# Mixture-of-experts block: scatter with add replaced by plain scatters to one row per rank, summed at the end

**Trace summary.** How to read it: one execution, slowest core, us unless ns; L and a number is a source line. 1 busy time by engine, 2 the same in 40 slices (tenths; PEclk the granted TensorE clock), 3 DMA queues, 4 the chain that set the end, 5 groups by cost and what they waited for, 6 DMA issues and landing times.

```text
span 1453.6 us, 38403 instructions
## 1 busy us (share of the span) xinstructions
PE 1024.8 (70%) x13505; PEld 942.3 (65%) x13506; DVE 728.2 (50%) x1468; ACT 690.4 (47%) x1434; POOL 655.2 (45%) x846
## 2 busy tenths in 40 slices
PE   6149999996711665868777778777877777777762
PEld 5048888885601555767767767767866776766762
DVE  2545665664699884344443343434344335454542
ACT  0665555553210335455545445444455445565651
POOL 2000011012000306666666666666666666666663
PEclk9569999999555557999999999998999998899997
DMA  9300000002210104343433233325233325464655
GB/s 231 111 1 6 7 6 7 7 6 75 98 54 0 52 0 118 79 118 65 95 82 79 44 82 79 81 45 114 47 82 87 70 42 147 104 162 101 162 135 161
DMA packets 69017, 110.51 MB, mean 76 GB/s; under 512 B 10243, under 2 KB 47141, under 8 KB 68358
## 3 DMA queue, kind: packets, MB, share of 16 engines
q0 software_dynamic: 34368, 38.26, 16.5%
q1 hardware_dynamic: 34630, 72.00, 16.0%
HBM read 82.01 MB, written 28.21 MB: 76 GB/s over the span
## 4 chain that ended last, share of the span: by engine, by line
issue 20%; POOL 19%; DMA 17%; POOLq 4%; DVE 2%; DVEq 0%; PE 0%
DMA ya_d<-part,put_at 16%; POOL xg L1060 9%; POOL ya_d L543 4%; POOL put_at L1066 3%; POOL get_at L1066 2%; DVE wall L1229 2%; POOLq L1056 1%; POOL yb_d L543 1%; POOLq L1066 1%; POOLq L1067 1%; POOLq L1005 1%; DMA xg<-xrow_d,get_at 0%; POOLq L998 0%; DMA ysum<-yb_d 0%; POOL kept_at L1066 0%
## 5 line engine op out<-in xcount | busy, mean ns | idle before, releaser
L1133 PE MATMUL ops<-w2h,hidh 128*128 128x192 f16 x1032 | 277.0, 268 | 156.5 <-DVE hidl L1249 156.2
L1123 PE MATMUL hps<-xT,w1h 128*128 128x128 f16 x2064 | 290.6, 222 | 24.5 <-DVE w1lb L1222 18.5
L1235 DVE TENSOR_SCALAR part<-ops,weight 128x192 f32<-128x192 f32 x172 | 71.9, 418 | 463.0 <-DMA ya_d<-part,put_at 266.7
L1133 PE MATMUL ops<-w2h,hidl 128*128 128x192 f16 x1032 | 276.6, 268 | 0.0
L1133 PE MATMUL ops<-w2l,hidh 128*128 128x192 f16 x1032 | 276.4, 268 | 0.0
L1060 POOL DMA_INDIRECT xg<-xrow_d,get_at x174 | 195.8, 1125 | 101.7 <-POOL get_at L1066 72.1
L1123 PE MATMUL hps<-xTb,w1lb 97*128 97x128 f16 x1032 | 231.9, 225 | 0.0
L1123 PE MATMUL hps<-xT,w1hr 128*128 128x128 f16 x1032 | 229.1, 222 | 0.0
L1123 PE MATMUL hps<-xT,w1l 128*128 128x128 f16 x1032 | 228.8, 222 | 0.0
L1197 ACT ACTIVATE hidh<-hps 128x512 f16<-128x512 f32 x344 | 169.9, 494 | 115.9 <-PE hps L1123 109.3
L1133 PEld LDWEIGHTS ops<-w2h,hidh 128*128 128x128 f16 x1032 | 110.1, 107 | 171.4 <-DVE hidl L1249 169.8
(11 more groups left out here) (207 smaller groups left out, 2199.9 us busy)
## 6 DMA issues: line engine op xcount, KB each, us to landing
raw<-in_W SPq DMA_DIRECT2D x33, 576.0 KB, 3.7
raw<-in_W SPq DMA_DIRECT2D x33, 384.0 KB, 3.1
raw1r<-in_W SPq DMA_DIRECT2D x66, 192.0 KB
xp<-in_xpT SPq DMA_DIRECT2D x9, 384.0 KB, 8.4
xg<-xrow_d,get_at POOLq DMA_INDIRECT x174
xrow_d<-xrow SPq DMA_DIRECT2D x1, 1904.0 KB, 6.0
yb_d<-zeros SPq DMA_DIRECT2D x1, 1728.0 KB, 9.5
attn_d<-ao SPq DMA_DIRECT2D x32, 51.0 KB
```

Of the source, the lines that this page charges most:

```text
L1123: mm = nc.tensor.matmul(o, w, x, start=(k == 0), stop=(k == len(terms) - 1))
L1133: mm = nc.tensor.matmul(ops[i][:, 0:D], a[i][:, col], w[par][:, wcol], start=(c == 0 and a is hidh and w is w2h), stop=(c == KM - 1 and a ...
L1235: nc.vector.tensor_scalar(part[i][:, :], ops[i][:, 0:D], weight[:, i:i + 1], 1.0 / WSCALE, ALU.mult, ALU.mult).then_inc(s_ev[i], 1)
```

**Starting point.**

| What | Value |
|---|---|
| median of 3 runs (lowest to highest) | 1454.65 us (1452.02 to 1455.02) |
| span of the profiled execution | 1453.6 us |
| busy: PE, DVE, ACT, POOL | 1024.8, 728.2, 690.4, 655.2 us |
| 900 to 1100 us: PE, DVE, ACT, POOL busy | 152.2, 77.8, 101.0, 134.2 us of 200 |
| granted clock of PE, 900 to 1100 us | 0.93 |
| 1440 to 1454 us (the end): DVE busy, DMA | 3.8 us, 299 GB/s |
| chain that ended last | issue 20%, POOL 19%, DMA 17% |

**Computes.**

```python
def ffn(x):                                    # D=192, M=768, G=4, E=8, KG=2, KE=4
    xf = x.reshape(-1, D)
    ggates, gidx = topk_gates(xf @ Wg + bg, KG)
    gw = einsum('nk,nkg->ng', ggates, one_hot(gidx, G))
    egates, eidx = topk_gates(einsum('nd,gde->nge', xf, We) + be, KE)
    ew = einsum('ngk,ngke->nge', egates, one_hot(eidx, E))
    combine = gw[:, :, None] * ew
    y = zeros_like(xf)
    for g in range(G):
        h = gelu(einsum('nd,edm->enm', xf, W1[g]) + b1[g][:, None, :])
        o = einsum('enm,emd->end', h, W2[g]) + b2[g][:, None, :]
        y = y + einsum('end,ne->nd', o, combine[:, g, :])
    return y
h = h + ffn(layernorm(h))
```

**Change tried.** The two tensors with add become one tensor `y_d` of 8 x 2,176 rows. Routing gives each token and expert a destination row, N x rank + token, where rank counts the token's eight experts. The gathered row carries it beside the gates (256 values a row instead of 224). The scatters have no add and are issued in the turn of their own granule. The lists of experts are packed one after another by granule, so that VectorE copies the row numbers of any turn with one index; GpSimd copies nothing. The `h` that was stored into `ya_d` stays in SBUF. The first four ranks are loaded during the loop, the last four at the end, and VectorE adds the eight into `h`.

```diff
 # route, VectorE
+            nc.vector.memset(second[:, :, 0], 0.0)
+            link(nc.vector.tensor_copy(second[:, :, 1], sel_g[:, :, 0, 0]))
+            link(nc.vector.tensor_tensor(second[:, :, 2], sel_g[:, :, 0, 0], sel_g[:, :, 0, 1], ALU.add))
+            link(nc.vector.tensor_tensor(second[:, :, 3], second[:, :, 2], sel_g[:, :, 0, 2], ALU.add))
+            link(nc.vector.tensor_scalar(second[:], second[:], float(KE), None, ALU.mult))
+            link(nc.vector.tensor_tensor(rank_e[:], rank_e[:], second[:].unsqueeze(3).broadcast_to(by_group), ALU.add))
...
+            nc.vector.scalar_tensor_tensor(out=xrow[:, :, D + GE:XROW], in0=rank_e[:].rearrange("p t g e -> p t (g e)"),
+                                           scalar=float(N), in1=token[:, :].unsqueeze(2).broadcast_to([P, NT, GE]),
+                                           op0=ALU.mult, op1=ALU.add).then_inc(s_row, 1)
             def keep_list(e, par):
+                first = dve.value_load(gran0[0:1, bass.ds(e, 1)], min_val=0, max_val=MAXG)
                 dve.wait_ge(s_lf, e + 1)
-                nc.vector.tensor_copy(codes[:, bass.ds(e * SLOTS, SLOTS)], bank[2 + par][:, 0:SLOTS]).then_inc(s_lev, 1)
+                dve.wait_ge(s_lev, e + 1)
+                nc.vector.tensor_copy(codes[:, bass.ds(first * 2, SLOTS)], bank[2 + par][:, 0:SLOTS]).then_inc(s_lev, 1)
 # experts, SyncE
+            def load_terms(ranks):
+                for r in ranks:
+                    sp.dma_start(ysum[:, r, :], term[r]).then_inc(s_y[r], 16)
+            with sp.Fori(0, FIRST_DONE // 2 + 1) as e_pair:
+                load_pair(e_pair)
+            first_done = sp.value_load(gran0[0:1, FIRST_DONE:FIRST_DONE + 1], min_val=1, max_val=MAXG)
+            for i in range(2):
+                sp.wait_ge(s_put[i], first_done * 16 + 16)
+            load_terms(range(KE))
+            with sp.Fori(FIRST_DONE // 2 + 1, GE // 2) as e_pair:
+                load_pair(e_pair)
...
+            load_terms(range(KE, TOP))
 # experts, GpSimd
-            def turn(n, new_rows):
...
+            def get(n):
+                pool.wait_ge(s_idx, n)
+                pool.wait_ge(s_xf, n)
+                pool.wait_ge(s_used, n)
                 pool.sem_inc(s_pool_turn, 1)
                 for i in range(2):
                     pool.indirect_dma_start(xrow[i][:, :], None, d["xrow"][:, :],
                                             bass.IndirectOffsetOnAxis(ap=get_at[:, i:i + 1], axis=0)).then_inc(s_get, 16)
+            def put(i, g):
+                pool.wait_ge(s_ev[i], g + 2)
+                pool.sem_inc(s_pool_turn, 1)
+                pool.indirect_dma_start(d["y"][:, :], bass.IndirectOffsetOnAxis(ap=put_at[i][:, :], axis=0),
+                                        part[i][:, :], None).then_inc(s_put[i], 16)
...
+            with pool.Fori(0, total) as g:
+                get(g + 2)
+                put(0, g)
+                put(1, g)
 # experts, VectorE
+            def choose(n):
+                nc.vector.tensor_copy(get_at[:, :], slots[:, bass.ds((n - 1) * 2, 2)]).then_inc(s_idx, 1)
             def evacuate(i, g):
                 dve.wait_ge(s_l2[i], g + 2)
-                dve.wait_ge(s_put[i], g * 16 + 48)
+                dve.wait_ge(s_put[i], g * 16 + 16)
+                nc.vector.tensor_copy(put_at[i][:, :], dest[:, i:i + 1])
...
                 evacuate(0, g)
                 take_weights(g + 2)
+                choose(g + 3)
...
                 evacuate(1, g)
...
+            for r in range(TOP):
+                dve.wait_ge(s_y[r], 16)
+                for k, (t0, t1) in enumerate(OUT_TILES):
+                    cols = slice(D * t0, D * t1)
+                    if r > 0:
+                        dve.wait_ge(s_sum, (r - 1) * len(OUT_TILES) + k + 1)
+                    nc.vector.tensor_tensor(flat[:, cols], flat[:, cols], ysum[:, r, cols],
+                                            ALU.add).then_inc(s_fin if r == TOP - 1 else s_sum, 1)
```

More of the change, by code:

```diff
@@ L28 @@
 IMG_TILES, TXT_TILES = S_IMG * B // P, S_TXT * B // P
-NPADDED = N + P
-XROW = D + GE
+NPADDED = N + 2 * P
+XROW = D + 2 * GE
+TOP = KG * KE
 SLOTS = 18
@@ L36 @@
 SG = P // B
+MAXG = N * KG * KE // GRAN + GE
+FIRST_DONE = GE - E
+LIST = 2 * (MAXG + 2 * SPAN) + SLOTS
 def build(nc, io):
@@ L50, in build @@
                  xrow=dram("xrow_d", [NPADDED, XROW]), b1s=dram("b1s_d", [2, GE, M], F16),
-                 y=[dram("ya_d", [NPADDED, D]), dram("yb_d", [NPADDED, D])])
+                 y=dram("y_d", [TOP * N + 2 * P, D]))
         ident = sb("ident", [P, P])
@@ L54, in build @@
         h = sb("h", [P, NT, D])
-        slots = sb("slots", [P, GE * SLOTS], I32)
+        slots = sb("slots", [P, LIST], I32)
         n_gran = sb("n_gran", [1, GE], I32)
@@ L64, in build @@
                sb("raw2", [P, KM * D])]
-        part = [sb(f"part{i}", [P, D]) for i in range(2)]
-        put_at = [sb(f"put_at{i}", [P, 1], I32) for i in range(2)]
         s_raw = [ctx.enter_context(nc.semaphore(f"raw_weights{i}_in")) for i in range(3)]
-        s_put = [ctx.enter_context(nc.semaphore(f"part{i}_added")) for i in range(2)]
-        early = raw, part, put_at, s_raw, s_put
+        early = raw, s_raw
         route(nc, io, ident, h, d, slots, tables, early)
-        experts(nc, io, ident16, d, slots, tables, early)
+        experts(nc, io, ident16, h, d, slots, tables, early)
 def front(nc, io, ident, ident16, h0, d):
@@ L538, in load_raw @@
         sp.dma_start(raw[2][:, :], io["W2"][bass.ds(e, 1), :, :].rearrange("o p n -> (o p) n")).then_inc(s_raw[2], 16)
-def put_part(pool, d, i, part, put_at, s_put):
-    pool.indirect_dma_start(d["y"][i][:, :], bass.IndirectOffsetOnAxis(ap=put_at[i][:, :], axis=0),
-                            part[i][:, :], None, compute_op=ALU.add).then_inc(s_put[i], 16)
 def route(nc, io, ident, h, d, slots, tables, early):
     n_gran, gran0, spans = tables
-    raw, part, put_at, s_raw, s_put = early
+    raw, s_raw = early
     ctx = ExitStack()
@@ L578, in route @@
         xTr = sb("x2Tr", [DR, NT, P])
-        zeros = sb("zeros", [P, NPADDED // P * D])
+        pads = sb("pads", [P, 2, XROW])
+        pad_put = sb("pad_put", [P, 2, GE], I32)
+        token = sb("token", [P, NT])
+        sel_g, sel_e = sb("sel_g", [P, NT, 1, G]), sb("sel_e", [P, NT, G, E])
+        second = sb("second", [P, NT, G])
         gl = sb("gl", [P, NT, 1, G])
@@ L604, in route @@
         rhs_e = sb("rhs_e", [P, 2, NT, SLOTS], F16)
[L605 to L608, removed]
+        codes = sb("codes", [P, LIST])
+        pos_code = sb("pos_code", [P, LIST])
+        pad_row = sb("pad_row", [P, 2])
+        empty = sb("empty", [P, LIST])
         tot = sb("tot", [1, GE])
@@ L629, in route @@
         s_ct, s_ctev, s_b2f, s_b2ev = sem("combT_full"), sem("combT_copied"), sem("b2_full"), sem("b2_added")
-        s_first = sem("first_parts_set")
         s_comb, s_mf = sem("weights_ready"), sem("mask_and_code_spread")
@@ L644, in _ @@
                              (iota, io["iota"]), (code, io["code"][:, :]), (pad_row, io["pad_row"][:, :]),
-                             (earlier, io["earlier"][:, :])):
+                             (earlier, io["earlier"][:, :]), (token, io["token"][:, :])):
                 sp.dma_start(dst[:], src).then_inc(s_in, 16)
@@ L648, in _ @@
                 load_raw(sp, io, 0, step, raw, s_raw)
[L649 to L652, removed]
+            sp.wait_ge(s_z, 3)
+            sp.dma_start(d["xrow"][N:NPADDED, :].rearrange("(i p) d -> p i d", p=P), pads[:, :, :]).then_inc(s_zout, 16)
             sp.wait_ge(s_b1, 1)
@@ L655, in _ @@
             sp.dma_start(d["b1s"][1], b1l[:, :]).then_inc(s_b1out, 16)
-            sp.wait_ge(s_row, 1)
+            sp.wait_ge(s_row, 2)
             sp.dma_start(d["xrow"][0:N, :].rearrange("(p t) d -> p t d", t=NT), xrow[:, :, :]).then_inc(s_rowout, 16)
-            sp.wait_ge(s_b2ev, 1)
-            sp.dma_start(d["y"][0][0:N, :].rearrange("(p t) d -> p t d", t=NT), h[:, :, :]).then_inc(s_zout, 16)
-            sp.wait_ge(s_zout, 64)
+            sp.wait_ge(s_zout, 16)
             sp.wait_ge(s_b1out, 32)
@@ L665, in _ @@
         def _(pool):
-            nc.gpsimd.memset(zeros[:, :], 0.0).then_inc(s_z, 1)
-            pool.wait_ge(s_z, 1)
+            nc.gpsimd.memset(pads[:, :, 0:D + GE], 0.0).then_inc(s_z, 1)
+            nc.gpsimd.iota(pad_put[:, :, :], [[P, 2], [0, GE]], base=TOP * N, channel_multiplier=1).then_inc(s_z, 1)
+            pool.wait_ge(s_z, 2)
+            nc.gpsimd.tensor_copy(pads[:, :, D + GE:XROW], pad_put[:, :, :]).then_inc(s_z, 1)
             for n, cmp in enumerate((cmp_g, cmp_e)):
@@ L674, in _ @@
             nc.gpsimd.tensor_tensor(h[:], h[:], hb[:], ALU.add).then_inc(s_b2ev, 1)
[L676 to L684, removed]
         @block.scalar
@@ L707, in _ @@
                 nc.scalar.activation(ex[:], x[:], ACT.Exp).then_inc(s_exp, 1)
-            act.wait_ge(s_in, 160)
+            act.wait_ge(s_in, 176)
```

(127 more changed lines are left out.)

**Predicted.** It took a loop of waits through GpSimd's DMA queue as the bound, replaced by one of 10.1 us a granule. Perhaps 15 us gained, against about 10, 9 and 5 us of costs, gave 1462 us, between 1415 and 1495.

**After the run.** The kernel now needs 1.9% more time.

With the change the kernel took 1481.33 us (median of four runs, 1476.64 to 1492.19) against 1454.84 us for the kernel before (1452.02 to 1456.53). The ratio is 1.019, with a 95% interval of 1.016 to 1.023. The profiled execution took 1476.64 us, with a span of 1474.4 us; it is the fastest of the four, 20.8 us over the span of before.

A forecast was written before the change was run, and what follows sets the result against it.

The forecast's parts named there:

- the wait that the change removes: Expert loop before the change: VectorE idles 463 us before its 172 evictions, waiting for scatters with add to land.
- another of the same length: Expert loop after: gathers stand behind the second scatter, and layer 2's second half needs their transposes; 10.1 us a granule.
- the fixed costs of the eight rows: Outside the loop's turn: about 10 us more at the end, 9 us in routing, 5 us for loading four terms.
- The sum of the loop: Expert loop: eviction to scatter, two issues, gather landing, transposes and second half, row copy and eviction add to 10.1 us.
- 15 us of gain: Expert loop: the new turn of 10.1 us gains perhaps 15 us over 86 granules.
- The gather: Expert loop: lands about 3.3 us after its issue ended, some 4.1 us after it began.
- The transposes and second half: Expert loop, TensorE: transposes of gathered rows and the second half of layer 2 take 1.9 us.
- The two issues ahead of the gather's landing: Expert loop, GpSimd: two issues 1.31 us apart before the gather lands.
- The load of the first four rows amid the loop: Expert loop: loading four terms there costs about 5 us.
- The end: After the last scatter: eight additions of about 3.8 us instead of one, twice the load; about 10 us more.
- The cost of routing: Routing: a register load in each of 32 list copies and a few VectorE operations cost about 9 us.

**Why the prediction was right.**

- **The direction, and the main cause.** The forecast was "slower", with a chance of 0.54, hardly more than even: the wait that the change removes is replaced by another of the same length, and the fixed costs of the eight rows decide. That held. The changed kernel took 1481.33 us against 1454.84 us. In its loop the two gathers stand in GpSimd's program behind the second scatter, and that scatter waits for the last matmuls of the granule; the gathered rows are then needed before the next granule's second half. With the gathers moved ahead of the second scatter, and nothing else changed, the kernel took 1299.96 us, and a granule 8.19 us instead of 10.31. TensorE's wait shows the exchange: with the change it idled 220.7 us for gathered rows (47.0 before) and 12.5 us for VectorE (156.5 before). So the gathers' place in the program kept the loop at its old length, and the fixed costs made the kernel slower: about 8 us for loading the first four of a token's eight rows amid the loop, and 13.3 us at the end. What the new order would give with scatters with add was not measured.
- **The plain scatters did remove what they should.** VectorE's 463 us of idle time for scatters to land are gone; what it waits for ahead of its evictions is layer 2, 172.9 us. With add put back into the scatters of the changed kernel the time was 1512.85 us, 0.43 us more a granule. A scatter's issue takes 1.70 us with add and 1.09 us without; the granted clock in the loop was also lower with add, 0.90 instead of 0.92.
- **The sum of the loop was nearly right, its terms less so.** Forecast were 10.1 us a granule and 15 us of gain; the loop came to 10.21 us a granule when that load amid the loop was left out, the same as before the change, and no gain. The 15 us don't follow from the forecast's own figures either: 0.1 us over 86 granules is 9 us. The gather was taken to land 4.1 us after its issue began, and the median is 3.2 us. (The row that it was read from, a gather started at 897.87 us whose rows were transposed from 903.16 us on, gives 5.3 us.) The transposes and second half were taken at 1.9 us; they took 2.0 us in one granule and 3.65 us in the next, where the clock had fallen, which the forecast left out. The two issues ahead of the gather's landing were taken at 2.6 us and took 2.8 to 3.2 us. That these errors nearly cancel is luck.
- **The load of the first four rows amid the loop was mis-sized**: 5 us forecast, about 8 us measured (886.5 us of loop with it, 878.5 us without it). It held an expert's weights for 20.24 us, where the median in the same trace is 3.2 us.
- **The end was about right**: 10 us more forecast, 13.3 us measured (33.8 us from the last eviction to the end, 20.5 us before). The eight additions stand one behind another for 29.5 us.
- **The cost of routing was wrong**: 9 us forecast, for a register load in each of 32 list copies and a few VectorE operations. No row stood behind this term. The lists were done 2.1 us later than before (at 542.17 instead of 540.07 us, by the last copy), and the first gathered rows were read 0.9 us earlier than before. Two list copies came every 3.34 to 3.37 us, both without the register load and with it.
- **The size.** The forecast was 1462 us with a range of 1415 to 1495. Its terms add to 9 us of loss, which makes 1464; the profiled executions show 20.8 us. The loop, its load included, came out about 18.5 us above its terms and the end 3.3 us, while routing came out 9.9 us below. So the number is as near as it is partly by luck, since the missing loop gain and the missing cost of routing offset each other. The medians lie 26.5 us apart, 5.7 us more than the profiled executions; why the runs with the change spread over 15 us is open.

**What to carry to other kernels.**

When a wait is removed from a loop, write down the new loop as well: on an engine that takes its program in order, as GpSimd did here, whatever stands behind an instruction that waits for the end of a turn starts only then. A prefetch belongs ahead of that instruction, as early as its buffer is free; here moving the two gathers was worth 181 us, where the change without that move cost 26. A bulk load shouldn't be issued ahead of a small one that the next step needs, and its cost doesn't vanish by moving it to where another latency is waited for.

**What the runs showed of the hardware.**

**The clock fell in every other granule.** The changed kernel, busy time of PE, PEld, DVE, ACT and POOL in short stretches, then granted clock, DMA share and GB/s:

```profile
884.46:888.11 3.65, 3.65 (x28) 3.50 (x29) 0.35 (x3) 1.16 (x3) 0.13 (x1) 0.53 0.08 27
...
895.48:897.48 2.00, 2.00 (x28) 2.00 (x29) 1.20 (x4) 1.46 (x3) 0.10 (x1) 1.00 0.14 49
...
904.96:908.60 3.64, 3.64 (x28) 3.48 (x29) 0.35 (x3) 1.06 (x2) 0.00 (x0) 0.53 0.08 27
...
915.96:917.96 2.00, 1.99 (x24) 1.76 (x24) 0.35 (x3) 1.26 (x3) 0.11 (x1) 1.00 0.14 49
```

The same transposes and matmuls take 2.0 us at a granted clock of 1.00 (2.4 GHz) and 3.65 us at 0.53, almost wholly at 1.2 GHz. All four follow a wait of 2.5 to 2.6 us for the gather, so the length of the wait alone doesn't decide it; what does is not shown. With the gathers moved ahead the granted clock over the loop was 0.97, against 0.92 in the changed kernel and in the one before. The Trainium skill describes short bursts of matmuls between waits for DMA that bring the clock down again and again ("TensorE: Matmul & The Clock Gate", section "HAM oscillation — how this bites in real kernels"), in its example at every burst; the trace agrees in part, with 0.53 in two of these four bursts.

**A load waited behind the loads issued before it on the same engine.** Weights that land after 3.2 us by the median took 20.24 us behind 6.5 MB of terms. With the same load moved behind the last weights, a gather from another engine's queue (median 3.2 us) took 6.95 us beside it. The Trainium skill says that the DMA engines consume the descriptors of one queue in order and take turns between queues ("DMA: Bandwidth & Descriptors", section "Queues, rings and completion order"); both numbers agree with that.

**Indirect DMAs on GpSimd.** From the start of an eviction to the start of its scatter 1.23 us pass (888.20 to 889.43 us), 0.42 us of them the eviction itself, so about 0.8 us lie between its end and the scatter. The two gathers of a granule start 1.3 to 1.7 us apart in these turns.
